# Decoder layer in one kernel: feed-forward weights copied six and four tiles ahead, and the first attention's output product split by batch on two array halves

## The chip, the cores and the metric

The kernel runs on one core of a Trainium2 chip. The metric is device time in microseconds (us) for one execution. Runs of this kernel spread over about 0.6%.

## The reference

One decoder layer, normalised after each part, over 32 sequences of 64 positions with 128 features, in float32. What matters here, cut down:

```python
x = layernorm(x + attn(x, Wq, Wk, Wv, Wo, rel_bias))      # 16 heads of 64, bias by distance; ends in attn @ Wo
x = layernorm(x + local_attn(x, ctx, ctx, mask, ...))     # 16 heads of 8, windows of 32, ends in x @ W_o.T
# feed-forward: one of 8 experts for each sequence, chosen from its last position
last = x[:, -1, :]
sel = argmax(softmax(gelu(last @ Wp1 + bp1) @ Wp2 + bp2))
h = gelu(einsum('bsh,bhf->bsf', x, W1[sel]) + b1[sel])
out = (einsum('bsf,bfh->bsh', h, W2[sel]) + b2[sel]) @ Wo + bo
x = layernorm(x + 0.3 * out)
```

## The kernel before, in words

The 2048 tokens are 16 tiles of 128 rows, two sequences each (rows 0 to 63 and 64 to 127). All engines' programs are written out by hand, in the order in which they run; semaphores join them. There is no scheduler.

**Attention.** `step(t, ...)` on each engine does tile t of the first attention and tile t-1 of the second, with projections of later tiles put in between as filling (`y_unit`, `v_unit`). On TensorE a step runs: transposes of the probabilities, scores of the next tile (L986), probabilities times values (L1105), transposes for the second attention (L951), the output product of the first attention (L1125: eight products over `at`, summed in one PSUM bank), then `pv2` (L1012), a filling unit, the transpose of the normalised tile x1 (L1132), a filling unit, the query product (L1135), and so on. ACT copies `at` out of PSUM in two pieces, one for each sequence (L361), and L1125 waits for both. From L1125 a chain leads over VectorE (residual `z1` L768, mean and variance, `x1` L781) and GpSimd (the power, L539) to L1132. Each float32 product of the program is two matmul instructions in the trace.

**Feed-forward.** The second layer's weights are multiplied by the output weights first, so that a tile needs an up product, a gelu and a down product. Each sequence has its own expert, so a tile has two sets of weights. They lie in one large array `w12`; `choose(t, e)` copies the set of one sequence into slot t % 8 of `wsel`, VectorE the first sequence's (L868, followed by the addition of its second bias, L870), ACT the second's (L446). The place comes from a register that `expert(t)` loads from `sel` (L864 on VectorE, L442 on ACT, L549 on GpSimd). GpSimd adds the second sequence's bias (L555). `up(t)` (L1234) waits for both copies and for the gelu that last read its PSUM bank; ACT's `gelus(t)` (L438) follows; `down(t)` (L1244, two halves of 64 columns) waits for the gelu; VectorE's `tile(t)` adds the residual (L887), makes copies for a later tile, takes mean and variance (L893, L898, L904), and scales the tile before it (L877), once GpSimd has its power (L562). TensorE runs `up(t + 3)`, `down(t)` for t from 4 on. The experts of the first 28 sequences are chosen (first routing) before the feed-forward begins, those of the last four (second routing, `route_...(1)`) after tile 15 has come through the second attention, between VectorE's tiles 3 and 4.

Of the kernel before, what the change touches and what calls it, by code (L numbers as in the profile page):

```python
# [28 lines left out]
B, S, D = 32, 64, 128  # L29
TOK = B * S  # L30
P = 128
NT = TOK // P
# [3 lines left out]
J = H // 2  # L36
# [32 lines left out]
def build(nc, din, out_dram):  # L69
    with ExitStack() as ctx:  # L70
# [8 lines left out]
        TR = ctx.enter_context(nc.psum_tensor("TR", [P, 2, 512], F32))  # L79
# [37 lines left out]
        wo = sb("wo", [P, J, D])  # L117
# [30 lines left out]
        at = sb("at", [P, J, 2, S])  # L148
# [131 lines left out]
        def _(act):  # L280
# [152 lines left out]
            def gelus(t):  # L433
                need(act, s["f_ps"], t - HB + 1)
                act.wait_ge(s["h_ps"], t + 1)
                for f in range(FC):
                    for b in range(2):
                        A(ht[:, t % HB, b, f, :], up_bank(t)[:, (b * FC + f) * P + b * S:(b * FC + f) * P + b * S + S],  # L438
                          ACT.Gelu, bias=wsel[:, t % WS, b, O_B1 + f:O_B1 + f + 1]).then_inc(s["h_sb"], 1)

            def expert(t):
                return act.value_load(sel[0:1, 2 * t + 1:2 * t + 2], min_val=0, max_val=(E - 1) * WEXP)  # L442

            def choose(t, e):
                need(act, s["f_ps"], t - WS + 1)
                A(wsel[:, t % WS, 1, :], w12[:, bass.ds(e, WSEL)], ACT.Copy).then_inc(s["wsel1_ok"], 1)  # L446
# [14 lines left out]
            pt2_out(NT - 1)  # L461
            gelus(1)
            choose(3, expert(3))
            gelus(2)
            choose(4, expert(4))
            ot_out(NT - 1)
            gelus(3)
            choose(5, expert(5))
            gelus(4)
            choose(6, expert(6))  # L470
            x2t_out(NT - 1, G[:, 1, :])
            gelus(5)
            route_gelu(1, AV[:, 0, :])
            nc.scalar.preload_act_table(ACT.Exp)
            choose(7, expert(7))
            route_exp(1)
            nc.scalar.preload_act_table(ACT.Gelu)
            for t in range(6, NT):
                if t + 2 < NT:
                    if t + 2 == NT - 2:  # L480
                        act.wait_ge(s["sel_ok"], 2)
                    e = expert(t + 2)
                gelus(t)
                if t + 2 < NT:
                    choose(t + 2, e)


        @block.gpsimd
# [105 lines left out]
        def _(dve):  # L594
# [268 lines left out]
            def expert(t):  # L863
                return dve.value_load(sel[0:1, 2 * t:2 * t + 1], min_val=0, max_val=(E - 1) * WEXP)  # L864

            def choose(t, e):
                need(dve, s["f_ps"], t - WS + 1)
                v.tensor_copy(wsel[:, t % WS, 0, :], w12[:, bass.ds(e, WSEL)]).then_inc(s["wsel0_ok"], 1)  # L868
                cols = slice(t * D, (t + 1) * D)
                v.tensor_tensor(x2[0:S, cols], x2[0:S, cols], w12[0:S, bass.ds(e + O_B2, D)], ALU.add  # L870
                                ).then_inc(s["b2_add0"], 1)
# [8 lines left out]
            def tile(t, ahead=None, e=None):  # L880

                c = t % 2
                dve.wait_ge(s["f_ps"], t + 1)
                dve.wait_ge(s["b2_add0"], t + 1)
                dve.wait_ge(s["b2_add1"], t + 1)
                cols = slice(t * D, (t + 1) * D)
                v.scalar_tensor_tensor(out=x2[:, cols], in0=SC[:, c, 0:D], scalar=0.3, in1=x2[:, cols],  # L887
                                       op0=ALU.mult, op1=ALU.add).then_inc(s["y3_ok"], 1)
                if ahead is not None:
                    choose(ahead, e)  # L890
                dve.wait_ge(s["y3_ok"], t + 1)
                apart(dve, s["wait_apart"])
                v.bn_stats(st3[:, :], x2[:, cols]).then_inc(s["st3_ok"], 1)  # L893
                if t:
                    scale(t - 1)
                dve.wait_ge(s["st3_ok"], t + 1)
                apart(dve, s["wait_apart"])
                v.bn_aggr(mv3[:, c, :], st3[:, :]).then_inc(s["mv3_ok"], 1)  # L898
                if ahead is not None and ahead + 1 < NT and t >= 4:
                    if ahead + 1 == NT - 2:  # L900
                        dve.wait_ge(s["sel_ok"], 2)
                    e = expert(ahead + 1)
                dve.wait_ge(s["mv3_ok"], t + 1)
                v.tensor_scalar(ve3[:, c:c + 1], mv3[:, c, 1:2], EPS, None, ALU.add).then_inc(s["ve3_ok"], 1)  # L904
                return e
# [13 lines left out]
            for t in range(2, 6):  # L919
                choose(t, expert(t))  # L920
            out_norm(NT - 1)
            tile(0)
            variance2(NT - 1, 1)
            tile(1, 6, expert(6))
            norm2(NT - 1)
            tile(2, 7, expert(7))
            tile(3)
            route_logits(1, AV[:, 0, :])
            route_probs(1)
            route_index(1)  # L930
            dve.wait_ge(s["x2_keep"], NT)
            e = expert(8)
            for t in range(4, NT):
                e = tile(t, t + 4 if t + 4 < NT else None, e)
            scale(NT - 1)


# [1 line left out]
        def _(pe):  # L939
# [114 lines left out]
            def step(t, odd, prev=True, nxt=True, fill=True, q=None, final=False):  # L1054
# [67 lines left out]
                    transposes(G, s2_block, free2, s["pt2_ps"])  # L1122
                pe.wait_ge(s["at_sb"], 2 * (t + 1))
                for j in range(J):
                    last = mm(TR[:, 0, 0:D], at[:, j, :, :].rearrange("p b q -> p (b q)"), wo[:, j, :],  # L1125
                              start=(j == 0), stop=(j == J - 1))
                last.then_inc(s["wo_ps"], 1)
                if prev:
                    pv2(t - 1, 1 - c)
# [98 lines left out]
            def up(t):  # L1228
                need(pe, s["h_sb"], 2 * FC * (up_before(t) + 1))
                for f in range(FC):  # L1230
                    for b in range(2):
                        if f == 0:
                            pe.wait_ge((s["wsel0_ok"], s["wsel1_ok"])[b], t + 1)
                        last = mm(up_bank(t)[:, (b * FC + f) * P:(b * FC + f + 1) * P],  # L1234
                                  wsel[:, t % WS, b, f * P:(f + 1) * P], x2t[:, t * P:(t + 1) * P],
                                  start=True, stop=True)
                last.then_inc(s["h_ps"], 1)

            def down(t):
                need(pe, s["y3_ok"], t - 1)  # L1240
                for f in range(FC):
                    pe.wait_ge(s["h_sb"], 2 * FC * t + 2 * f + 2)
                    for b in range(2):
                        last = mm(SC[b * S:(b + 1) * S, t % 2, 0:D], ht[:, t % HB, b, f, :],  # L1244
                                  wsel[:, t % WS, b, O_W2 + f * D:O_W2 + (f + 1) * D],
                                  start=(f == 0), stop=(f == FC - 1))
                last.then_inc(s["f_ps"], 1)
# [17 lines left out]
            out_product(NT - 1)  # L1265
            up(4)
            down(2)
            pe.wait_ge(s["x2_ok"], NT)
            nc.tensor.transpose(G[:, 1, 0:P], x2s[:, :], ident[:, :]).then_inc(s["x2t_ps"], 1)
            up(5)  # L1270
            down(3)
            pe.wait_ge(s["x2t_sb"], NT)
            route_hidden(1, AV[:, 0, :])
            route_logits(1, AV[:, 0, :])
# [58 lines left out]
```

## Time and profile before

| | |
|---|---|
| three timed runs | 355.14, 356.18 and 357.35 us, median 356.18 |
| the profiled execution | 355.02 us, its span 353.2 us |
| mean granted clock of TensorE | 0.967 of 2.4 GHz |
| TensorE matmul busy | 311.9 us, 88% of the span |
| VectorE busy | 253.8 us, 72% |
| ACT busy | 196.8 us, 56% |
| GpSimd busy | 122.6 us, 35% |
| L1125, 256 matmul instructions | 32.8 us busy |

Busy time counts instructions at work; matmuls overlap, so a busy TensorE is not one at its peak. Times inside the span are counted from its start; the attention steps reach to about 298 us, the feed-forward from there to the end. The span and the profiled execution's time differ by what lies around the program.

### The profile page before, as it was taken

Reading aid. Unit: us, or ns where it says so; the run is one execution under the profiler, and the core shown is the slowest. Engines: PE = TensorE matmul, PEld = TensorE weight load, DVE = VectorE, ACT = ScalarE, POOL = GpSimd, SP = SyncE. Lnnn points to the kernel's source line nnn. Section 1 sums busy time; section 2 is a strip of 40 time slices with the busy share of each in tenths; the row PEclk is TensorE's granted clock in tenths of the full one; section 3 lists DMA queues with packets and bytes.
Section 4 is the critical chain, followed back from the end, with each engine's and each line's share of the span. In section 5 each row is a group of like instructions: output and inputs, shape, how many; then the busy total and the mean of one; then the engine's idle time right before and its main releaser. Section 6 shows DMA issues by size and latency. Waiting matters only on the chain.

```text
span 353.2 us, 9878 instructions
## 1 busy us (share of the span) xinstructions
PE 311.9 (88%) x3546; PEld 248.3 (70%) x3546; DVE 253.8 (72%) x675; ACT 196.8 (56%) x428; POOL 122.6 (35%) x179
## 2 busy tenths in 40 slices
PE   6898899999999998999899999999998886976772
PEld 5867676878587767786877787678866674854551
DVE  0575487778877887788688868795979846655565
ACT  3466375646556556564656565565645365867440
POOL 3014325142605161525242423434242521233343
PEclk9699999999999999999999999999999999697898
DMA  6330061000100000010001000100003000000001
GB/s 210 98 110 17 0 161 32 17 0 19 32 15 14 22 15 9 15 30 15 0 15 30 15 0 15 30 15 0 15 15 121 0 4 0 2 9 22 23 26 45
DMA packets 18197, 10.84 MB, mean 31 GB/s; under 512 B 4544, under 2 KB 17984, under 8 KB 18176
## 3 DMA queue, kind: packets, MB, share of 16 engines
q1 hardware_dynamic: 17632, 10.09, 10.3%
q10 hardware_dynamic: 416, 0.29, 0.3%
q8 instruction: 12, 0.20, 0.2%
q0 software_dynamic: 128, 0.20, 0.2%
q14 instruction: 9, 0.07, 0.1%
HBM read 9.51 MB, written 1.06 MB: 30 GB/s over the span
## 4 chain that ended last, share of the span: by engine, by line
PE 34%; issue 28%; DVE 14%; POOL 10%; ACT 7%; DMA 2%; POOLq 2%; DVEq 1%; SPq 0%; ACTq 0%
PE AV L943 5%; PE TR L1125 5%; PE SC L1155 4%; PE AV L945 4%; PE AV L944 4%; POOL kbd L511 4%; POOL rs L539 2%; ACT at L361 2%; DMA w<-in_WqT 2%; DVE mx L649 2%; DVE s L607 2%; DVE s L654 2%; POOL x L555 2%; ACT Y L295 2%; DVE x L781 2%
## 5 line engine op out<-in xcount | busy, mean ns | idle before, releaser
L539 POOL TENSOR_TENSOR rs<-ve,half 128x1 f32<-128x1 f32 x16 | 8.8, 551 | 115.6 <-DVE ve L775 115.6
L520 POOL TENSOR_TENSOR p<-s,rc 128x512 f32<-128x512 f32 x32 | 33.4, 1045 | 38.0 <-DVE rc L632 37.9
L312 ACT ACTIVATE s<-s 128x512 f32<-128x512 f32 x32 | 20.1, 631 | 36.3 <-DVE s L654 36.3
L295 ACT ACTIVATE Y<-AV 128x512 f32<-128x512 f32 x48 | 28.3, 597 | 16.9 <-PE AV L945 15.7
L1125 PE MATMUL TR<-wo,at 128*128 128x128 f32 x256 | 32.8, 281 | 4.0 <-ACT at L361 3.4
L511 POOL TENSOR_TENSOR kbd<-ktb,headmask 128x512 f32<-128x512 f32 x32 | 32.7, 1045 | 8.3 <-ACT ktb L304 8.3
L1125 PEld LDWEIGHTS TR<-wo,at 128*128 128x128 f32 x256 | 29.8, 191 | 7.7 <-ACT at L361 7.7
L986 PE MATMUL SC<-Y,xts 128*64 128x256 f32 x256 | 31.4, 386 | 0.7 <-ACT Y L295 0.7
L1105 PEld LDWEIGHTS AV<-pt,V 64*64 64x64 f32 x1024 | 28.4, 134 | 4.6 <-issue 3.7
L1105 PE MATMUL AV<-pt,V 64*64 64x64 f32 x1024 | 30.5, 221 | 0.4 <-ACT x2t L326 0.4
L943 PE MATMUL AV<-xhi,mhi 128*128 128x256 f32 x96 | 30.8, 321 | 0.0
L643 DVE TENSOR_TENSOR s<-SC,maskadd 128x512 f32<-128x512 f32 x32 | 21.9, 688 | 10.6 <-PE SC L1155 10.6
L654 DVE TENSOR_TENSOR s<-s,mx 128x512 f32<-128x512 f32 x32 | 29.3, 921 | 0.0
L944 PE MATMUL AV<-xlo,mhi 128*128 128x256 f32 x96 | 27.3, 284 | 0.0
L376 ACT ACTIVATE x1t<-TR 128x128 f32<-128x128 f32 x16 | 4.4, 278 | 40.9 <-PE TR L1132 40.9
L945 PE MATMUL AV<-xhi,mlo 128*128 128x256 f32 x96 | 27.1, 283 | 0.0
L607 DVE TENSOR_TENSOR s<-SC,bias 128x512 f32<-128x512 f32 x32 | 22.0, 687 | 4.1 <-PE SC L986 3.7
L986 PEld LDWEIGHTS SC<-Y,xts 128*64 128x64 f32 x256 | 16.9, 136 | 10.5 <-issue 1.7
L943 PEld LDWEIGHTS AV<-xhi,mhi 128*128 128x128 f32 x96 | 18.8, 196 | 7.0 <-ACT Y L295 6.0
L626 DVE TENSOR_REDUCE sm<-s 128x8 f32<-128x512 f32 x32 | 21.7, 677 | 1.1 <-ACT s L308 1.1
L299 ACT ACTIVATE V<-AV 128x512 f32<-128x512 f32 x32 | 18.5, 597 | 6.1 <-PE AV L945 6.1
L951 PE MATMUL G<-ident,s 128*128 128x128 f32 x128 | 19.1, 292 | 2.8 <-ACT s L312 1.7
(155 smaller groups left out, 770.6 us busy)
## 6 DMA issues: line engine op xcount, KB each, us to landing
ctxt<-in_ctxT SPq DMA_DIRECT2D x8, 128.0 KB, 2.3
xk<-in_x SPq DMA_DIRECT2D x8, 128.0 KB, 2.1
w<-in_W SPq DMA_DIRECT2D x1, 1024.0 KB, 5.6
Y<-in_W2T SPq DMA_DIRECT2D x1, 1024.0 KB, 6.7
out_x<-x SPq DMA_DIRECT2D x16, 64.0 KB, 1.5
xt_in<-in_xTr SPq DMA_DIRECT2D x7, 128.0 KB, 2.5
xts<-in_xT SPq DMA_DIRECT2D x7, 128.0 KB, 2.3
w<-in_WkT SPq DMA_DIRECT2D x2, 256.0 KB, 4.3
```

The lines of the kernel that those rows point to most:

```text
L295: A(Y[:, :, u, :], y_bank(u).rearrange("p (a t) -> p a t", a=2), ACT.Copy).then_inc(s["y_sb"], 1)
L511: pl.tensor_tensor(kbd[:, b, :, :], ktb[:, b * S:(b + 1) * S].unsqueeze(1).broadcast_to([P, J, S]), headmask[:, :].unsqueeze(2).broadcast_ ...
L520: pl.tensor_tensor(p1[:, js, :, :].rearrange("p j b k -> p (j b) k"), s1[:, js, :, :].rearrange("p j b k -> p (j b) k"), rc1[:, js, :].rea ...
L607: v.tensor_tensor(s1[:, js, :, :], SC[:, hh, :].rearrange("p (j b k) -> p j b k", j=4, b=2), bias[:, js, :].unsqueeze(2).broadcast_to([P, ...
L643: v.tensor_tensor(s2[:, heads(hh), :], SC[:, hh, :].rearrange("p (h k) -> p h k", h=J), maskadd[:, bass.ds(t, 1), :].broadcast_to([P, J, S ...
L654: v.tensor_tensor(s2[:, heads(hh), :], s2[:, heads(hh), :], wide2(mx2, hh), ALU.subtract).then_inc(s["s2_sub"], 1)
L943: mm(out, lhi, rhi, start=True, stop=False)
L944: mm(out, lhi, rlo, start=False, stop=False)
L945: return mm(out, llo, rhi, start=False, stop=True)
L986: last = mm(dst[:, :, b, :], xts[:, c * P + b * S:c * P + (b + 1) * S], Y[:, par, 4 * hh:4 * hh + 4, c * P + b * S:c * P + (b + 1) * S], s ...
L1105: last = mm(AV[par * S:(par + 1) * S, b, j * S:(j + 1) * S], V[rows, c, h * HD:(h + 1) * HD], pt1[rows, j, par * S:(par + 1) * S], start=T ...
L1125: last = mm(TR[:, 0, 0:D], at[:, j, :, :].rearrange("p b q -> p (b q)"), wo[:, j, :], start=(j == 0), stop=(j == J - 1))
```

## The change

Four edits. VectorE copies the weights of tile t+6 in its tile t (before: t+4; tiles 0 and 3 had no copy), and loads the register for the next copy right behind the copy's addition instead of between L898 and L904. ACT copies those of tile t+4 behind the gelu of tile t (before: t+2). TensorE issues `up(5)` and `down(3)` ahead of the last transpose of `x2s` instead of behind it. And the output product of the first attention is issued as two products for each of the eight pieces, each with the 64 columns of one sequence, written to that sequence's 64 rows of the same PSUM bank.

```diff
@@ ACT
             choose(3, expert(3))
+            choose(4, expert(4))
             gelus(2)
-            choose(4, expert(4))
+            choose(5, expert(5))
             ot_out(NT - 1)
             gelus(3)
-            choose(5, expert(5))
+            choose(6, expert(6))
             gelus(4)
-            choose(6, expert(6))
+            choose(7, expert(7))
             x2t_out(NT - 1, G[:, 1, :])
             gelus(5)
             route_gelu(1, AV[:, 0, :])
             nc.scalar.preload_act_table(ACT.Exp)
-            choose(7, expert(7))
+            choose(8, expert(8))
             route_exp(1)
             nc.scalar.preload_act_table(ACT.Gelu)
+            choose(9, expert(9))
             for t in range(6, NT):
-                if t + 2 < NT:
-                    if t + 2 == NT - 2:
+                if t + 4 < NT:
+                    if t + 4 == NT - 2:
                         act.wait_ge(s["sel_ok"], 2)
-                    e = expert(t + 2)
+                    e = expert(t + 4)
                 gelus(t)
-                if t + 2 < NT:
-                    choose(t + 2, e)
+                if t + 4 < NT:
+                    choose(t + 4, e)
@@ VectorE, tile(t, ahead, e)
                 if ahead is not None:
                     choose(ahead, e)
+                if ahead is not None and ahead + 1 < NT and t >= 4:
+                    if ahead + 1 == NT - 2:
+                        dve.wait_ge(s["sel_ok"], 2)
+                    e = expert(ahead + 1)
                 dve.wait_ge(s["y3_ok"], t + 1)
...
                 v.bn_aggr(mv3[:, c, :], st3[:, :]).then_inc(s["mv3_ok"], 1)
-                if ahead is not None and ahead + 1 < NT and t >= 4:
-                    if ahead + 1 == NT - 2:
-                        dve.wait_ge(s["sel_ok"], 2)
-                    e = expert(ahead + 1)
                 dve.wait_ge(s["mv3_ok"], t + 1)
@@ VectorE, the feed-forward's tiles
-            tile(0)
+            tile(0, 6, expert(6))
             variance2(NT - 1, 1)
-            tile(1, 6, expert(6))
+            tile(1, 7, expert(7))
             norm2(NT - 1)
-            tile(2, 7, expert(7))
-            tile(3)
+            tile(2, 8, expert(8))
+            tile(3, 9, expert(9))
             route_logits(1, AV[:, 0, :])
...
-            e = expert(8)
+            e = expert(10)
             for t in range(4, NT):
-                e = tile(t, t + 4 if t + 4 < NT else None, e)
+                e = tile(t, t + 6 if t + 6 < NT else None, e)
@@ TensorE, step
                 for j in range(J):
-                    last = mm(TR[:, 0, 0:D], at[:, j, :, :].rearrange("p b q -> p (b q)"), wo[:, j, :],
-                              start=(j == 0), stop=(j == J - 1))
+                    for b in range(2):
+                        last = mm(TR[b * S:(b + 1) * S, 0, 0:D], at[:, j, b, :], wo[:, j, :],
+                                  start=(j == 0), stop=(j == J - 1))
                 last.then_inc(s["wo_ps"], 1)
@@ TensorE, the feed-forward
             up(4)
             down(2)
+            up(5)
+            down(3)
             pe.wait_ge(s["x2_ok"], NT)
             nc.tensor.transpose(G[:, 1, 0:P], x2s[:, :], ident[:, :]).then_inc(s["x2t_ps"], 1)
-            up(5)
-            down(3)
             pe.wait_ge(s["x2t_sb"], NT)
```

Line numbers in the changed kernel are two to five higher than before. VectorE in one tile from tile 4 on, before (L864 is the register load, L868 and L870 the copy and its addition, L904 the added epsilon):

```order
L887 SCALAR_TENSOR_TENSOR x<-SC,x 128x128
L868 ISA
L868 COPY wsel<-w 128x514
L870 ISA
L870 TENSOR_TENSOR x<-x,w 64x128
L893 BN_STATS st<-x 128x6
L877 TENSOR_SCALAR x<-x,mv,rs 128x128
L898 BN_AGGR mv<-st 128x2
L864 TENSOR_LOAD sel
L864 ISA x2
L904 TENSOR_SCALAR ve<-mv 128x1
```

and after:

```order
L889 SCALAR_TENSOR_TENSOR x<-SC,x 128x128
L870 ISA
L870 COPY wsel<-w 128x514
L872 ISA
L872 TENSOR_TENSOR x<-x,w 64x128
L866 TENSOR_LOAD sel
L866 ISA x2
L899 BN_STATS st<-x 128x6
L879 TENSOR_SCALAR x<-x,mv,rs 128x128
L904 BN_AGGR mv<-st 128x2
L906 TENSOR_SCALAR ve<-mv 128x1
```

The load has moved ahead of the statistics; the copy itself stands where it stood, but for a tile two later.

TensorE in one attention step, from the values product to `pv2` and the first filling, before and after:

```order
L1105 MATMUL AV<-pt,V 64x64 x32
L951 MATMUL G<-ident,s 128x128 x8
L1125 MATMUL TR<-wo,at 128x128 x8
L1012 MATMUL G<-vbd,pt 64x18 x16
L943 MATMUL AV<-wvhi,xhi 128x512
```

```order
L1107 MATMUL AV<-pt,V 64x64 x32
L953 MATMUL G<-ident,s 128x128 x8
L1128 MATMUL TR<-wo,at 64x128 x16
L1014 MATMUL G<-vbd,pt 64x18 x16
L945 MATMUL AV<-wvhi,xhi 128x512
```

Sixteen products of 64 rows of output stand in place of eight of 128; nothing else moves.

ACT behind the gelu of tile 5, up to the copy that follows the gelu of tile 6, before and after (L336 and L341 belong to the second routing):

```order
L336 ACTIVATE gp<-AV,bp 128x4
L474 ACT_TABLE_LOAD
L442 TENSOR_LOAD sel
L442 ISA x2
L446 ISA
L446 ACTIVATE wsel<-w 128x514
L341 ACTIVATE pexp<-lg,lm 4x8
L477 ACT_TABLE_LOAD
L442 TENSOR_LOAD sel
L442 ISA x2
L438 ACTIVATE ht<-G,wsel 128x64 x4
L446 ISA
```

```order
L475 ACT_TABLE_LOAD
L442 TENSOR_LOAD sel
L442 ISA x2
L446 ISA
L446 ACTIVATE wsel<-w 128x514
L341 ACTIVATE pexp<-lg,lm 4x8
L478 ACT_TABLE_LOAD
L442 TENSOR_LOAD sel
L442 ISA x2
L446 ISA
L446 ACTIVATE wsel<-w 128x514
L442 TENSOR_LOAD sel
```

A second copy (for tile 9) now stands between the last table load and the gelu of tile 6.

## Rows read from the trace of the kernel before

**Rows 1.** The profile page, its first line and the lines of its chain.

```profile
span 353.2 us, 9878 instructions
...
PE AV L943 5%; PE TR L1125 5%; PE SC L1155 4%; PE AV L945 4%; PE AV L944 4%; POOL kbd L511 4%; POOL rs L539 2%; ACT at L361 2%; DMA w<-in_WqT 2%; DVE mx L649 2%; DVE s L607 2%; DVE s L654 2%; POOL x L555 2%; ACT Y L295 2%; DVE x L781 2%
```

**Rows 2.** Waits, 70:280: waiter <- waited for: us in total, times, longest.

```profile
PE TR L1132 <- DVE x L781: 4.2, 12, 0.4
...
PE TR L1125 <- ACT at L361: 1.9, 6, 0.3
```

**Rows 3.** Timeline, TensorE, attention: start us, us, engine, line, operation, count, idle.

```profile
170.30 2.05 PE L1125 MATMUL TR<-wo,at 128*128 128x128 f32 x16 [0.32 <-ACT at L361]
172.28 1.11 PE L1012 MATMUL G<-vbd,pt 128*64 128x18 f32 x32
...
175.57 0.38 PE L1135 MATMUL TR<-x1t,xwq 128*128 128x128 f32 x2
175.79 0.27 PE L1018 MATMUL G<-ident,on 128*128 128x128 f32 x1
...
182.10 1.95 PE L986 MATMUL SC<-Y,xts 128*64 128x256 f32 x16
```

**Rows 4.** Timeline, all engines, feed-forward tile 8 and the start of 9.

```profile
334.65 0.29 DVE L887 SCALAR_TENSOR_TENSOR x<-SC,x 128x128 f32<-128x128 f32 x1 [0.29 <-PE SC L1244]
334.86 0.42 DVE L868 COPY wsel<-w 128x514 f32 x1
334.92 0.65 ACT L446 ACTIVATE wsel<-w 128x514 f32 x1
335.20 0.27 DVE L870 TENSOR_TENSOR x<-x,w 64x128 f32<-64x128 f32 x1
...
335.43 1.13 PE L1234 MATMUL TR<-x2t,wsel 128*128 128x128 f32 x8 [0.82 <-DVE wsel L868]
...
335.85 0.17 DVE L898 BATCH_NORM_AGGREGATE mv<-st 128x2 f32<-128x6 f32 x1
336.48 0.15 DVE L904 TENSOR_SCALAR ve<-mv 128x1 f32<-128x1 f32 x1 [0.47 <-DVE mv L898]
...
336.49 0.66 PE L1244 MATMUL SC<-wsel,ht 128*64 128x128 f32 x8
...
336.94 0.93 ACT L438 ACTIVATE ht<-TR,wsel 128x64 f32<-128x64 f32 x4 [1.37 <-PE TR L1234]
337.19 0.29 DVE L887 SCALAR_TENSOR_TENSOR x<-SC,x 128x128 f32<-128x128 f32 x1 [0.56 <-PE SC L1244]
...
337.73 0.54 DVE L870 TENSOR_TENSOR x<-x,w 64x128 f32<-64x128 f32 x1
```

**Rows 5.** Timeline, the same engines, around the second routing.

```profile
317.60 0.15 DVE L904 TENSOR_SCALAR ve<-mv 128x1 f32<-128x1 f32 x1
317.71 0.29 DVE L887 SCALAR_TENSOR_TENSOR x<-SC,x 128x128 f32<-128x128 f32 x1
317.98 0.55 POOL L562 TENSOR_TENSOR rs<-ve,half 128x1 f32<-128x1 f32 x1 [0.18 <-POOL x L555]
...
322.04 0.29 DVE L887 SCALAR_TENSOR_TENSOR x<-SC,x 128x128 f32<-128x128 f32 x1 [0.59 <-issue]
```

**Rows 6.** Line L864: duration ns min/median/max, first and last start.

```profile
L864 DVEq TENSOR_LOAD <-sel x16: 303/309/548, 297.8 to 340.9; - x16
```

**Rows 7.** Timeline, VectorE, the last tiles.

```profile
346.03 0.29 DVE L887 SCALAR_TENSOR_TENSOR x<-SC,x 128x128 f32<-128x128 f32 x1
...
348.76 0.29 DVE L887 SCALAR_TENSOR_TENSOR x<-SC,x 128x128 f32<-128x128 f32 x1
```

**Rows 8.** Timeline; windows, whose third figure from the end is granted clock.

```profile
326.43 2.05 PE L1234 MATMUL TR<-x2t,wsel 128*128 128x128 f32 x8 [0.82 <-DVE wsel L868]
...
328.41 1.12 PE L1244 MATMUL SC<-wsel,ht 128*64 128x128 f32 x8
...
327.00:328.00 1.00, 1.00 (x6) 1.00 (x6) 0.17 (x2) 0.00 (x0) 0.29 (x1) 0.50 0.02 7
```

## The prediction

> **What bounds the kernel now.** I read the page first. Its chain that ended last gives no line more than 5%, and the output product of the first attention, L1125, is one of the largest [rows 1]: nothing single holds the span, so each of the two places that the change touches has to be read in its own stretch.
>
> *The attention steps* (16, up to about 298 us). In the view of waits over 70 to 280 us the matmul queue waits very little; what it waits for is the short normalisation before L1132 and ACT's copy of `at` before L1125, a few tenths at most each time [rows 2]. TensorE's own order sets the pace here, with a short detour from L1125 over VectorE and GpSimd to L1132 in every step. So a shorter L1125 comes through in full, as z, x1, L1132 and all that follow start from its end; what is saved only after its end does not, because L1132 waits for x1 all the same.
>
> *The feed-forward* (about 298 us to the end). In the timeline of one warm tile [rows 4] there is a ring: the residual sum of tile t (L887, 334.65), behind it on VectorE the copy of weights for tile t+4 (L868, 334.86 + 0.42 = 335.28), behind that the up product of t+4 (L1234, 335.43), behind that in TensorE's order the down product of t+1 (L1244, 336.49), and then the residual sum of t+1 (337.19). Once round is 337.19 - 334.65 = 2.54 us, and no engine is full in it. ACT's copy (334.92 + 0.65) lands in time for a later tile, so the ring goes over VectorE's copy alone.
>
> **The change, part by part.**
>
> *1. The split product.* Per step L1125 issues 16 instructions in 2.05 us [rows 3]; afterwards 32, each 64 columns of weights wide with the same 128 columns streamed, alternating between the two halves of the array. Three prices. L986 runs that form (128 rows, 64 columns, halves taking turns) with 16 instructions of 256 columns in 1.95 us [rows 3]: the same streamed columns as 32 of 128, with the last one shorter, so 1.90. L1244 is exactly the new form, 8 in 0.66 us [rows 4]; four times that is 2.64, but it counts start and run-out four times. If the halves did not overlap, a second 16 at L1125's own pace would come on top, about 1.77 (2.05 less one run-out of 0.28). I take 1.90, from the row with the same amount of streaming: 0.15 less per step, 16 x 0.15 = **2.4 us**. The bounds: 0.59 more per step by L1244 (+9.4 in all), and on the other side what the next sentences allow.
>
> The row L1135 shows 0.22 us from its start to the next product, which has the same form (175.57 to 175.79), 0.11 for each of its two instructions and nothing else; from L1125 to L1012, which has 64-column weights, it is 1.98 for 16, 0.2 more than 16 x 0.11 [rows 3]. After the change L1125 and L1012 have the same form, and that 0.2 moves to L1125's front, where the queue mostly waits for `at` anyway. If it counted, it would be worth up to 15 x 0.2 = 3.0 more; I count nothing, since L1132 behind it waits for x1, which hangs on L1125's end. The Trainium skill has a rule for this step, in TensorEngine Tiling (Array Packing), section Key Properties: a change of tiling mode drains TensorE. By that rule alone the sum would be 3.0 lower; the waits at L1132 [rows 2] say that it is not.
>
> *2. The copies six and four tiles ahead.* In tile t VectorE now copies for t+6, so the up product of t+4 finds its weights two tiles old: the ring is open. The next limit is the fullest engine per tile. TensorE takes 1.06 for up (335.43 to 336.49) and 0.66 for down, 1.7. ACT: 0.93 + 0.65 = 1.6. VectorE: from L887 to L904 1.83 with the 0.47 hole before L904 in it, and 0.12 to the next tile [rows 4]. That hole is the register load of the next copy's address (L864: 0.31 for the load alone [rows 6]) which the sequencer does between L898 and L904. The change puts it behind the copy and the addition and ahead of the statistics. There it can hide under the addition of 0.27 at best wholly, at worst not at all, so VectorE's tile is 1.83 - 0.47 + 0.12 = 1.48 plus 0 to 0.47; I take 0.35, as the addition alone covers little of it: **1.85 us**. VectorE is the next bound.
>
> *3. The start of that stretch.* Tile 3 now carries a register load ahead of L887 and a copy with its addition. The load adds about 0.6 (the 0.47 hole and the 0.11 from L904 to L887 that no longer covers it); copy and addition add 0.34 + 0.27 (334.86 to 335.20, and its row [rows 4]). Against this, tile 3's scaling waits before for GpSimd's power, which ends at 317.98 + 0.55 = 318.53, 0.8 behind L887 [rows 5]; about 0.4 of the 1.2 falls into that. So the second routing and the first tile behind it (322.04 before [rows 5]) come **0.8 later**, bounds 0.3 and 1.2. The copy added to tile 0 sits in front of a wait for TensorE and costs nothing; without that cover it would be 0.6. ACT's copies for 4 and 9 stand one place earlier; the one for 9 delays the gelu of tile 6 by its 0.65, which VectorE's later start covers.
>
> *4. Up 5 and down 3 ahead of the last transpose.* TensorE reaches the second routing product about 1 us earlier, but VectorE's logits wait for VectorE's own tile 3. Worth nothing here; if it made the transpose wait, 0.1.
>
> *The sum of the feed-forward.* Tile 4's residual sum at 322.04 + 0.8 = 322.85; six tiles with a copy at 1.85: tile 10 at 333.95; five more without one. Those are in the trace: 346.03 to 348.76 for two, 1.4 each [rows 7]: tile 15 at 340.95. From there to the end of the span it is 353.2 - 348.76 = 4.44 as before [rows 1, 7]: 345.4, that is **7.8 us less**.
>
> The whole: the profiled execution took 355.02 us; 355.0 - 2.4 - 7.8 = 344.8. The three timed runs of before have their median 1.2 above that execution (and their fastest 0.1 above it), so I put 0.5 on it: **345.3 us**.
>
> **The rivals.**
> - *VectorE is slower than its sum* (chance 0.27). Where GpSimd's addition falls on VectorE's, the latter takes 0.54 instead of 0.27 (337.73 [rows 4]); with a denser VectorE this can be every tile, 6 x 0.27 = 1.6. And TensorE's granted clock can fall to 0.50 of 2.4 GHz, which is its 1.2 GHz level, as it did after an idle stretch behind the second routing: then a tile needs 1.98 for up and 1.12 for down [rows 8], 3.1 against 1.85, over the two tiles of such a stretch 2.5, most of it covered by TensorE's lead. For it: both are in the trace of before. Against: TensorE waits less at that place than before. Both together: 345.3 + 1.6 + 1 = 348.
> - *It goes better* (0.08): the load is hidden wholly, 6 x 0.35 = 2.1, and the 0.2 per step counts in part: 342.
> - *The change doesn't open the ring* (0.06): another wait holds the up product where the copy did. ACT's copy four ahead is behind the gelu in ACT's order, and the gelu behind its up product; if that closed a ring of the same length, only the 2.4 would be left: 353. Against it: ACT is done with its part in 1.6 of 2.54 us.
> - *The halves take turns with start and run-out* (0.04): 2.64 per step, the bound by L1244: 345.3 + 2.4 + 9.4 = 357. Against it: L986.
> - *The halves do not overlap* (0.05, the other side): each weight half is loaded and streamed alone; 32 at L1125's pace cost 1.77 more per step, 28.3 in all: 345.3 + 2.4 + 28.3 = 376, slower. It decides from the point where a step's product costs (356.2 - 347.7) / 16 = 0.53 more than before, 2.6 us, as the feed-forward's gain is then used up. Against it: L986 and L1244 both alternate between halves in one PSUM bank, and L1244's 8 in 0.66 are 0.08 each, run-out included, below L1125's 0.13. The Trainium skill, in TensorE: Matmul & The Clock Gate, Part 3 (The mechanism), says that a weight load overlaps matmuls in flight only where the row groups differ; both halves use all 128 rows, so by it the loads would not be hidden here and this rival would hold. The trace disagrees so far as its rows go: 0.08 per instruction leaves no room for a load and a stream one after the other at L1125's pace.
>
> **How the numbers follow.** The forecast has 0.50; its own range is 343 to 347.5 (register load 0 to 0.47 over six tiles, start 0.3 to 1.2, half a microsecond either way for runs). 80% needs the slower VectorE case as well, and the lower edge some of the better one: 342.5 to 350. Left out are most of the ring that stays shut, both slow products and the edges. A measurement of this kernel tells a change of about 1% from none, 3.6 us. Faster by over 1%: forecast, slower VectorE, better, and a little of the shut ring, 0.87. Within 1%: the rest of that, and the product at 2.64, 0.08. Slower by over 1%: 0.05.
>
> **What would show it.** In the profile after: 32 instructions of the split product in 1.9 us in each step, and L1132 still behind x1; the up product released no longer by VectorE's copy; residual sums 1.85 apart in tiles 4 to 10 and 1.4 after; VectorE with no 0.47 hole before the added epsilon; the first residual sum behind the second routing 0.8 later than the attention's gain puts it. The prediction is wrong if the product takes over 2.05, if the up product still starts right behind a copy, or if tiles 4 to 10 keep 2.5 us.

## The result and the profile after

| | before | after |
|---|---|---|
| timed runs, median (range) | 356.19 us (4 on the same chip) | **346.2 us** (345.3 to 347.33, 4) |
| ratio, with its 95% interval | 1 | **0.974** (0.970 to 0.978) |
| profiled execution, its span | 355.02, 353.2 us | 346.4, 344.6 us |
| mean granted clock of TensorE | 0.967 | 0.967 |

Here and below, a ratio leaves out the runs in which the chip was disturbed, while a median and a range count every run.

The page of the changed kernel, its span, the busy times, and the group of the split product (busy us, mean ns of one, idle before it):

```profile
span 344.6 us, 10390 instructions
PE 307.0 (89%) x3802; PEld 245.0 (71%) x3802; DVE 253.9 (74%) x675; ACT 195.9 (57%) x428; POOL 121.5 (35%) x179
...
L1128 PE MATMUL TR<-wo,at 128*64 128x128 f32 x512 | 31.5, 276 | 4.0 <-ACT at L361 3.4
```

VectorE's busy time is unchanged; TensorE's is 4.9 us less, 1.3 of it in the split product (31.5 us against 32.8). Most of what went is waiting. The 8.6 us of span split up as follows (start times of the output products and of VectorE's residual sums, which are L887 before and L889 after):

| stretch | before | after | difference |
|---|---|---|---|
| start of the program to the first output product | 34.63 | 34.23 | -0.40 |
| first to last output product (15 steps) | 251.97 | 250.95 | -1.02 |
| last output product to residual sum of tile 2 | 28.43 | 28.38 | -0.05 |
| tiles 2 to 4 (second routing) | 7.01 | 8.14 | +1.13 |
| tiles 4 to 15 | 26.72 | 18.43 | -8.29 |
| tile 15 to the end | 4.44 | 4.47 | +0.03 |

The first line is not the change: in these traces that product starts anywhere between 32.8 and 34.9 us.

**The attention step.** TensorE's timeline (start, us, engine, line, operation, count, idle before it), the same step as in [rows 3]:

```profile
169.28 1.97 PE L1128 MATMUL TR<-wo,at 128*64 128x128 f32 x32 [0.32 <-ACT at L361]
171.08 1.06 PE L1014 MATMUL G<-vbd,pt 128*64 128x18 f32 x32
...
173.61 0.33 PE L1135 MATMUL TR<-ident,x 128*128 128x128 f32 x1 [0.56 <-DVE x L783]
```

And the view of waits over 70 to 280 us, the line that answers to L1132 in [rows 2]:

```profile
PE TR L1135 <- DVE x L783: 6.2, 12, 0.6
```

The product takes 1.97 where it took 2.05. `pv2` starts 1.80 behind the product's start instead of 1.98, so TensorE is 0.18 ahead there; but the transpose L1135 waits for x1 as before, and longer: 6.2 in 12 waits, 4.2 before, which is 0.17 more each time. Only the 0.08 at the product's own end reaches the next step (1.02 over 15 steps is 0.07 each).

**A tile of the feed-forward.** The timeline of tile 6 and the start of tile 7, all engines, which answers to [rows 4]:

```profile
325.71 0.29 DVE L889 SCALAR_TENSOR_TENSOR x<-SC,x 128x128 f32<-128x128 f32 x1
...
325.92 0.42 DVE L870 COPY wsel<-w 128x514 f32 x1
...
326.06 0.66 PE L1247 MATMUL SC<-wsel,ht 128*64 128x128 f32 x8 [0.44 <-DVE x L889]
326.25 0.28 DVE L872 TENSOR_TENSOR x<-x,w 64x128 f32<-64x128 f32 x1
...
326.65 1.16 PE L1237 MATMUL TR<-x2t,wsel 128*128 128x128 f32 x8
326.75 0.29 DVE L899 BATCH_NORM_STATS2 st<-x 128x6 f32<-128x128 f32 x1 [0.22 <-issue]
...
327.42 0.15 DVE L906 TENSOR_SCALAR ve<-mv 128x1 f32<-128x1 f32 x1
327.53 0.29 DVE L889 SCALAR_TENSOR_TENSOR x<-SC,x 128x128 f32<-128x128 f32 x1
```

The up product L1237 has no copy as its releaser any more, and VectorE's residual sums have no wait for TensorE: now TensorE's down product waits for VectorE's residual sum. The hole of 0.47 ahead of the added epsilon is gone (L906 follows at once), and 0.22 of it has come back ahead of the statistics, behind the moved register load. A tile, counted from its residual sum to the next one, takes 327.53 - 325.71 = 1.82.

**Around the second routing** (tile 2, tile 3, tile 4), the answer to [rows 5]:

```profile
313.56 0.29 DVE L889 SCALAR_TENSOR_TENSOR x<-SC,x 128x128 f32<-128x128 f32 x1 [0.42 <-issue]
...
316.87 0.29 DVE L889 SCALAR_TENSOR_TENSOR x<-SC,x 128x128 f32<-128x128 f32 x1 [0.60 <-POOL x L557]
317.08 0.42 DVE L870 COPY wsel<-w 128x514 f32 x1
317.31 0.50 POOL L557 TENSOR_TENSOR x<-x,w 64x128 f32<-64x128 f32 x1 [0.26 <-POOL rs L564]
317.42 0.54 DVE L872 TENSOR_TENSOR x<-x,w 64x128 f32<-64x128 f32 x1
...
319.58 0.45 POOL L557 TENSOR_TENSOR x<-x,w 64x128 f32<-64x128 f32 x1 [0.26 <-POOL rs L564]
319.67 0.39 DVE L721 TENSOR_SCALAR prob<-pexp,lr 4x8 f32<-4x8 f32 x1
...
321.70 0.29 DVE L889 SCALAR_TENSOR_TENSOR x<-SC,x 128x128 f32<-128x128 f32 x1 [0.59 <-issue]
```

From tile 2 to 3 it is 3.31 (2.68 before), the idle 0.60 of the register load being new (the view names GpSimd's addition as its releaser, but that one had ended by 316.33; without the load, in e9 below, the idle is gone); from 3 to 4 it is 4.83 (4.33), with a copy and an addition more. Twice an operation of VectorE is longer than elsewhere where GpSimd's addition runs at the same time: the addition L872 with 0.54 (0.28 in tile 6), and the routing's L721 with 0.39 (0.22 in the kernel before). Both begin about 0.1 behind GpSimd's addition. The kernel before shows the same: its L870 takes 0.54 at 337.73, where GpSimd's addition had begun 0.21 earlier (337.52), and 0.27 at 335.20, where it began 0.06 later (335.26).

### The profile page after: what moved, and what is told of

Its sections match the earlier page's. It is cut to its first block, busy times and chain, and to the rows that moved or that the text cites. A ratio compares the mean times of both kernels' runs of the same rounds, so it can differ in the third digit from the quotient of the medians.

```text
span 344.6 us, 10390 instructions
## 1 busy us (share of the span) xinstructions
PE 307.0 (89%) x3802; PEld 245.0 (71%) x3802; DVE 253.9 (74%) x675; ACT 195.9 (57%) x428; POOL 121.5 (35%) x179
## 4 chain that ended last, share of the span: by engine, by line
PE 35%; issue 27%; DVE 15%; POOL 10%; ACT 7%; DMA 2%; POOLq 2%; DVEq 1%; SPq 0%; ACTq 0%
PE AV L945 5%; PE TR L1128 5%; PE SC L1158 5%; PE AV L947 4%; PE AV L946 4%; POOL kbd L513 4%; POOL rs L541 2%; DMA w<-in_WqT 2%; ACT at L361 2%; DVE mx L651 2%; DVE s L609 2%; DVE s L656 2%; POOL x L557 2%; DVE x L783 2%; PE TR L1135 1%
## 5 line engine op out<-in xcount | busy, mean ns | idle before, releaser
L1128 PE MATMUL TR<-wo,at 128*64 128x128 f32 x512 | 31.5, 276 | 4.0 <-ACT at L361 3.4
L1128 PEld LDWEIGHTS TR<-wo,at 128*64 128x64 f32 x512 | 27.6, 137 | 7.7 <-ACT at L361 7.7
```

Source lines behind the costliest of these rows:

```text
L1128: last = mm(TR[b * S:(b + 1) * S, 0, 0:D], at[:, j, b, :], wo[:, j, :], start=(j == 0), stop=(j == J - 1))
```

## The experiments

Each profile below is set against the profile of the change in the same units: starts of output products and of residual sums. The timed runs of one kernel spread by more than most of these edits are worth, so what is worth under 1% is read from these spacings. A spacing is called by the tile that it starts with: tile 5 is the time from the residual sum of tile 5 to that of tile 6.

### The split alone: e1

The kernel before with only this edit:

```diff
-                    last = mm(TR[:, 0, 0:D], at[:, j, :, :].rearrange("p b q -> p (b q)"), wo[:, j, :],
-                              start=(j == 0), stop=(j == J - 1))
+                    for b in range(2):
+                        last = mm(TR[b * S:(b + 1) * S, 0, 0:D], at[:, j, b, :], wo[:, j, :],
+                                  start=(j == 0), stop=(j == J - 1))
```

> The kernel before with the split output product alone. Theory A (the split and the copies are two separate gains; the split is worth what the start of the first copy of feed-forward weights gained between the two traces, 1.5 us): span 353.2 - 1.5 = 351.7, the product 1.97 us a step, residual sums of the feed-forward 2.54 apart as before. Rival (the split brings nothing by itself, and the 1.5 came from elsewhere): 353.2. Rival (it brings more, as the next product's 0.2 counts too): 351.7 - 2 = 349.7 or below.

Measured: 354.99 us against 354.16 for before, ratio 0.9998 (0.9972 to 1.0023). In its trace the product takes 1.97, and the first to the last product 251.15 (251.97 before): 0.8 us. So the split is worth about 1 us, too little for these runs to show; the 1.5 expected had 0.4 in it that belongs to the start of the program. Its feed-forward is the ring in its clean form, since TensorE's granted clock was 1.0 (the 2.4 GHz level) throughout tiles 4 to 15 here:

```profile
331.23 0.29 DVE L887 SCALAR_TENSOR_TENSOR x<-SC,x 128x128 f32<-128x128 f32 x1 [0.29 <-PE SC L1245]
331.44 0.42 DVE L868 COPY wsel<-w 128x514 f32 x1
332.00 1.13 PE L1235 MATMUL TR<-x2t,wsel 128*128 128x128 f32 x8 [0.82 <-DVE wsel L868]
333.06 0.66 PE L1245 MATMUL SC<-wsel,ht 128*64 128x128 f32 x8
...
333.77 0.29 DVE L887 SCALAR_TENSOR_TENSOR x<-SC,x 128x128 f32<-128x128 f32 x1 [0.56 <-PE SC L1245]
```

Every tile with a copy takes 2.54, tiles 4 to 15 24.26. The profiled execution of before had 26.72 there, because tiles 4 and 5 took 3.61 and 3.92 at a granted clock of 0.50 [rows 8]:

```profile
325.65 0.29 DVE L887 SCALAR_TENSOR_TENSOR x<-SC,x 128x128 f32<-128x128 f32 x1 [1.63 <-PE SC L1244]
...
329.57 0.29 DVE L887 SCALAR_TENSOR_TENSOR x<-SC,x 128x128 f32<-128x128 f32 x1 [1.94 <-PE SC L1244]
```

So of the 8.29 that tiles 4 to 15 gained, 5.83 is the ring at full clock (24.26 - 18.43) and 2.46 is the low clock that the ring had let through.

### The feed-forward alone: e2

The changed kernel with the output product of before put back (the diff of e1 the other way round).

> The change without the split (copies, register load and TensorE's order of the feed-forward changed). Theory A: 344.6 + 1.5 = 346.1 span, first weight copy of the feed-forward where it was before, 298.6, residual sums 1.8 apart in tiles 4 to 10. Rival (the two parts need each other): gain well under 7 us.

Measured: 348.56 us (348.18 to 349.37), ratio 0.9835 (0.9796 to 0.9874); span 346.3. Products 2.05, first to last 252.18; residual sums 1.82, 2.19, 1.83, 1.84, 1.82, 1.72 apart, tiles 4 to 15 18.46. The whole gain in the feed-forward is there without the split, and the products lose the 1.2 that the split gives. The span is 1.7 above that of the change: these 1.2 and another 0.7 in the last output product, which ran partly at the low clock here and took 2.75, less 0.3 at the start.

### Is it the alternation of the halves? e3

```diff
-                for j in range(J):
-                    for b in range(2):
+                for b in range(2):
+                    for j in range(J):
```

The same 32 instructions, first all of one half, then all of the other.

> The change with the split product's loops swapped: all eight pieces of the first half, then all eight of the second, so that consecutive products no longer alternate between the halves of the array. If the overlap comes from alternating halves, each instruction costs what one of 128 columns does, 32 x 0.107 + 0.28 = 3.7 us a step against 1.97, 16 x 1.7 = 27 more: span about 372. If a 64-column product is quick by itself, whatever stands beside it: 1.97 and 344.6.

Measured: 370.33 us (367.96, 372.69), ratio 1.044 (1.037 to 1.051). One product in its timeline, in the three pieces into which the view cuts it (between them stand the first instructions of `pv2`):

```profile
161.72 3.00 PE L1128 MATMUL TR<-wo,at 128*64 128x128 f32 x29
...
164.56 0.38 PE L1128 MATMUL TR<-wo,at 128*64 128x128 f32 x2
...
164.78 0.27 PE L1128 MATMUL TR<-wo,at 128*64 128x128 f32 x1
```

From 161.72 to 165.05 it is 3.33, 1.36 more than alternating; 16 times that is 21.8, and the spans differ by 366.1 - 344.6 = 21.5. Less the last run-out, an instruction costs (3.33 - 0.28)/31 = 0.098 in turn and (1.97 - 0.28)/31 = 0.055 alternating; 0.107 had been expected in turn. The split pays only in the order in which neighbours in the queue go to different halves; in the other order it is the rival that ends slower.

That other order also makes neighbours add to the same 64 rows of PSUM, and no run separates this from the half of the array. Against it speaks that adding costs nothing at full width: the transposes of the same step, each written to a place of its own, take (1.09 - 0.27)/7 = 0.117 an instruction, and the product of before, which adds eight times to one place, (2.05 - 0.28)/15 = 0.118.

```profile
160.53 1.09 PE L953 MATMUL G<-ident,s 128*128 128x128 f32 x8
```

### Which part opened the ring? e6 and e7

VectorE's copies back to four ahead, the rest of the change kept (e6):

```diff
-            tile(0, 6, expert(6))
+            tile(0)
...
-            tile(1, 7, expert(7))
+            tile(1, 6, expert(6))
...
-            tile(2, 8, expert(8))
-            tile(3, 9, expert(9))
+            tile(2, 7, expert(7))
+            tile(3)
...
-                e = tile(t, t + 6 if t + 6 < NT else None, e)
+                e = tile(t, t + 4 if t + 4 < NT else None, e)
```

> The change with VectorE's copies four ahead again (ACT stays four ahead, register load and TensorE's order as changed). Theory A (VectorE's copy closes the ring): residual sums of the warm tiles 2.5 apart again, the second routing about 1.2 earlier, span about 344.6 + 11 x 0.7 - 1.2 = 351, less by what the moved register load gives. Rival (ACT's copies held the up products): tiles stay near 1.8, span 344 to 345.

Measured: 354.91 us, ratio 1.0001 (0.9964 to 1.0037), the whole gain gone. Its timeline has the ring again:

```profile
333.63 0.67 DVE L870 COPY wsel<-w 128x514 f32 x1
...
334.44 1.13 PE L1237 MATMUL TR<-x2t,wsel 128*128 128x128 f32 x8 [1.07 <-DVE wsel L870]
...
336.20 0.29 DVE L889 SCALAR_TENSOR_TENSOR x<-SC,x 128x128 f32<-128x128 f32 x1 [0.95 <-PE SC L1247]
```

Residual sums are 2.54 to 2.78 apart at full clock; tiles 4 to 6 fell into a low clock, as two tiles had in the kernel before, and took 3.47, 3.92 and 3.92. The copy shown takes 0.67 instead of 0.42 (GpSimd's addition had begun 0.03 earlier), and in the ring that is paid in full: 2.78 for that tile.

ACT's copies back to two ahead, VectorE's left at six (e7): in ACT's program `choose(t + 4)` becomes `choose(t + 2)` again, with the order before it as in the kernel before.

> The change with ACT's copies two ahead as before (VectorE six ahead). Theory A (VectorE's copy closed the ring, ACT's is only needed around the second routing): up 8 about 3 us later, as its copy stands behind the gelu of tile 6 again, then tiles at 1.7 to 1.85; the last residual sum 0.3 to 1.5 us later, counted from the first. Rival (ACT's copies opened the ring): tiles near 2.5, 7 us later.

Measured: 349.73 us (348.48, 350.99), ratio 0.984 (0.978 to 0.990). The tiles right behind the second routing are slow, 2.74, 2.46 and 1.95 where the change has 1.82, 2.19 and 1.82, and from tile 7 on all is as in the change; tiles 4 to 15 take 19.78, 1.35 more. Where it waits:

```profile
325.34 1.25 PE L1235 MATMUL TR<-x2t,wsel 128*128 128x128 f32 x6 [2.27 <-ACT wsel L446]
```

ACT is busy with the routing's exponential and its table loads there, and a copy made two tiles ahead comes late. So the ring went over VectorE's copy, and ACT's two further tiles are worth about 1.3 us, once. Some of the 1.35 is the clock: it was 0.50 at 326 to 329, where the down product takes 1.12. Counted from the first residual sum, the last one is 2.7 later than in the change, more than the 1.5 allowed; the other 1.4 stands ahead of tile 1 and is again the low clock, as e8 shows next.

### The order on TensorE: e8

`up(5)` and `down(3)` back behind the last transpose of `x2s`.

> The change with up 5 and down 3 behind the last transpose again. Theory A (VectorE's own tile 3 sets the second routing): the second routing product 1 us later, the residual sum of tile 4 within 0.1 us of the change's. Rival (the order carries a part of the gain): tile 4 up to 1 us later.

Measured: 348.66 us (347.95, 349.38), ratio 0.981 (0.976 to 0.986), span 347.6. The spacings are those of the change: 3.34 and 4.81 from tile 2 to 4 (3.31 and 4.83), 18.43 from 4 to 15 (18.43). The second routing product (L1033) starts 1.39 behind tile 2's residual sum instead of 0.33, as expected, and that reaches nothing. The move is worth nothing here. The longer span comes from before that place, where the program is the same. Windows of this run and, below, of the change (PE, PEld, DVE, ACT, POOL busy; the granted clock is the third figure from the end):

```profile
299.00:302.00 3.00, 2.00 (x10) 1.73 (x9) 2.61 (x8) 2.40 (x3) 1.59 (x1) 0.50 0.01 3
...
305.00:308.00 3.00, 3.00 (x30) 2.73 (x30) 0.72 (x3) 0.95 (x2) 0.00 (x0) 0.50 0.00 0
308.00:311.00 3.00, 3.00 (x17) 2.54 (x17) 1.36 (x6) 1.72 (x6) 0.28 (x1) 0.50 0.00 0
```

```profile
299.00:302.00 3.00, 2.43 (x12) 2.14 (x11) 2.99 (x8) 2.27 (x4) 1.39 (x1) 0.50 0.01 3
...
305.00:308.00 3.00, 3.00 (x46) 2.68 (x43) 1.32 (x6) 2.55 (x9) 0.00 (x0) 1.00 0.00 0
```

In both, TensorE waited 2.31 for the first choice of experts, and the clock fell to 0.50 (its 1.2 GHz level) about the end of that wait. In the change the clock was back by 305, here only by 312, and the first two residual sums came 2.1 and 3.4 later, counted from the last output product. e7 shows the same (24.3 instead of 22.2 to the first sum, then 5.29 instead of 3.89). Why the low stretch was twice as long in these two runs is not shown.

### The register load: e4 and e5

Back between the aggregate and the added epsilon (e4), and one place further, behind the statistics (e5). The edit of e4:

```diff
                     choose(ahead, e)
-                if ahead is not None and ahead + 1 < NT and t >= 4:
-                    if ahead + 1 == NT - 2:
-                        dve.wait_ge(s["sel_ok"], 2)
-                    e = expert(ahead + 1)
...
                 v.bn_aggr(mv3[:, c, :], st3[:, :]).then_inc(s["mv3_ok"], 1)
+                if ahead is not None and ahead + 1 < NT and t >= 4:
+                    if ahead + 1 == NT - 2:
+                        dve.wait_ge(s["sel_ok"], 2)
+                    e = expert(ahead + 1)
```

> The change with the register load back between the aggregate and the added epsilon. Theory A (VectorE is the bound in tiles 4 to 9 and the load's place sets its tile): residual sums 1.9 to 1.95 apart instead of 1.82, up to 0.8 us longer in all. Rival (TensorE, at 1.65 to 1.85 a tile with its waits, is the bound): 1.82 stays.

Measured: spacings 1.97, 2.33, 1.96, 1.99, 1.97; tiles 4 to 15 19.16, 0.73 more than the change (timed 346.98, ratio 0.978, 0.975 to 0.981). Its timeline has the hole back ahead of the epsilon, 0.47 in tiles 4 and 5 and about half as long from tile 6 on, behind a scaling that takes 0.54 (0.33 in the change):

```profile
329.56 0.54 DVE L879 TENSOR_SCALAR x<-x,mv,rs 128x128 f32<-128x128 f32 x1
330.02 0.17 DVE L900 BATCH_NORM_AGGREGATE mv<-st 128x2 f32<-128x6 f32 x1
330.46 0.15 DVE L906 TENSOR_SCALAR ve<-mv 128x1 f32<-128x1 f32 x1 [0.27 <-DVE mv L900]
```

e5, the same lines put behind `v.bn_stats(...)` instead:

> The change with the register load one instruction later, behind the statistics, so that copy, addition and statistics cover it. Theory A: the hole of 0.22 us ahead of the statistics goes, residual sums about 1.6 apart in tiles 4 to 10, 1.3 us less in all, and 0.6 less for tile 5's hole. Rival (TensorE or ACT bound next): 1.7 or more.

Measured: spacings 1.69, 2.05, 1.70, 1.71, 1.68; tiles 4 to 15 17.80, 0.63 less (timed 348.39, ratio 0.982, 0.978 to 0.986, which can't tell it from the change; in its trace the last output product ran at the low clock and took 3.54). Its up products on TensorE:

```profile
328.25 1.16 PE L1237 MATMUL G<-x2t,wsel 128*128 128x128 f32 x8
...
329.93 1.16 PE L1237 MATMUL TR<-x2t,wsel 128*128 128x128 f32 x8
```

They are 1.68 apart, which is up and down back to back: TensorE has no gap left, and that is the 1.7 worked out from [rows 4]. VectorE waits for nothing from another engine in these tiles either, so both are at 1.7 now, and the 1.6 expected was not to be had.

This run also had a granted clock of 0.50 from 324 to 327, behind a stretch (320 to 323) with TensorE busy for 2.02 of 3.00, and its tiles there took 1.69, 2.05 and 1.70, as in e9 below, where it was 1.00. In the change itself it was 0.50 from 315 to 318, behind a stretch with TensorE busy for 1.52 of 3.00, and the spacings 3.31 and 4.83 there are those of e2 (3.33, 4.82), where it stayed at 1.00. So with the ring open a low clock in these two places cost nothing; in the kernel before, in tiles 4 and 5, it had cost 2.5.

### Tile 3 relieved: e9, and e12 against the change

e5, and the copy for tile 9 moved from tile 3 into tile 2:

```diff
+                if also is not None:
+                    choose(also, expert(also))
...
-            tile(2, 8, expert(8))
-            tile(3, 9, expert(9))
+            tile(2, 8, expert(8), also=9)
+            tile(3)
```

> As the run before, and VectorE makes the copies for tiles 8 and 9 both in its tile 2, where it waits 1.07 us for GpSimd's power, instead of one in tile 2 and one in tile 3. Theory A (the copy and its register load in tile 3 are what delays the second routing by 1.2 us): the residual sum of tile 4 about 1 us earlier, 1 us less than the run before in all. Rival (GpSimd's chain holds tile 3 anyway): no change.

Measured: 345.37 us (344.89 to 346.89), ratio 0.974 (0.970 to 0.978). The timeline of tiles 2 and 3:

```profile
313.91 0.29 DVE L889 SCALAR_TENSOR_TENSOR x<-SC,x 128x128 f32<-128x128 f32 x1 [0.42 <-issue]
...
314.92 0.60 DVE L870 COPY wsel<-w 128x514 f32 x1 [0.20 <-issue]
315.45 0.30 DVE L872 TENSOR_TENSOR x<-x,w 64x128 f32<-64x128 f32 x1
...
316.59 0.29 DVE L889 SCALAR_TENSOR_TENSOR x<-SC,x 128x128 f32<-128x128 f32 x1
...
320.91 0.29 DVE L889 SCALAR_TENSOR_TENSOR x<-SC,x 128x128 f32<-128x128 f32 x1 [0.60 <-issue]
```

(These lines are of e12, the same kernel.) Tile 2 waits for GpSimd's power anyway, and the second copy fits into that wait: 2.68 and 4.32, as in the kernel before. All of the 1.13 is back, and tiles 2 to 15 take 24.81 instead of 26.57. The two were then timed on one chip in five rounds.

> The changed kernel beside the faster variant, to compare the two on one chip. Expected 8.6 us of span below before.

> The variant with both copies in tile 2 and the register load behind the statistics. By the residual sums (tile 2 to tile 15 in 24.8 instead of 26.6 us) 1.8 us below the changed kernel. Rival (start of the program and TensorE's clock vary by more, so the gain is not to be seen in timed runs): intervals overlap.

Measured: the change 346.43 us (345.33 to 350.61), ratio 0.978 (0.973 to 0.983); e12 344.29 (343.86 to 346.73), ratio 0.970 (0.966 to 0.973). Tiles 2 to 15 give 1.76 between them, the medians 2.1, and the intervals just part. e12 is the fastest version found.

The change once more, in three rounds on another chip:

> The changed kernel once more, beside the next three. Theory A (split 1.0 to 1.1 us in all, 0.07 a step; the rest from the copies; VectorE sets the tiles) puts it 1.1 us, 0.3%, below the copies without the split. The rival (the two help each other) puts it 3 us below.

Measured: 348.33 us, of four runs 346.05, 346.06, 350.6 and 350.82; ratio 0.984 (0.977 to 0.992); its traced run has the spacings of the change (tiles 4 to 15 18.42). The runs of the change part by their mean granted clock: at 0.967 to 0.972 they took 345.3 to 347.3, at 0.963 348.7, at 0.954 350.6 to 350.8. With e8's trace the likely cause is a longer low stretch before tile 0; the runs at 0.954 were not traced, so that is not shown for them.

## Why the prediction held, and where its terms were off

The forecast was 345.3 us with a range of 342.5 to 350; measured were 346.2, and 346.4 and 348.3 in the repeats. The cause forecast is the one found, but two terms of its sum had the wrong size, and part of the closeness is luck. By its terms the profiled execution would have taken 344.8; it took 346.4, since the split gave 1.4 less and the feed-forward 0.6 less than forecast, and 0.4 at the start that belongs to no edit made up for some of it. The 0.5 added for the median of the timed runs hid another part: after the change the median lies 0.2 below the profiled execution, not above it.

- **The split product, mis-sized.** 1.90 was taken from L986, 1.97 was measured in all 16 steps. An instruction of 128 columns costs 0.055, whereas half of one of L986's 256 columns is 0.052 ((1.95 - 0.39)/15/2); over 31 that is the difference. So 0.07 to 0.08 per step instead of 0.15, 1.0 us in the profile instead of 2.4. The row with the same streaming was the right one to take: L1244's 2.64 was far off, and so was the 3.82 without overlap. The rule cited from the Trainium skill, TensorE: Matmul & The Clock Gate, Part 3 (The mechanism), would have made this product slower; the trace disagrees, with 0.055 per instruction when halves that use all 128 rows alternate, and e3's 0.098 when they don't.
- **The change of form, half the size.** `pv2` starts 0.18 sooner, but 0.08 of that is the shorter product itself, so 0.10 per step came free with the change of form, where 0.2 had been read from L1125. The transpose waited 0.56 instead of 0.40, and so it was worth nothing, as forecast: x1's chain decides. The rule of the Trainium skill, TensorEngine Tiling (Array Packing), section Key Properties, is that a change of tiling mode drains the engine. The trace agrees with it by these 0.10.
- **The ring, as forecast.** It opened; the up product's releaser went; VectorE became the bound with 1.82 (forecast 1.85), and TensorE's floor of 1.68 is just behind it (e5). From the start of the copy's addition to that of the statistics it is 0.50 instead of 0.19, so the moved register load costs 0.31 a tile, against 0.35 forecast. One tile of the six is off: tile 5 took 2.19, with a hole of 0.59 ahead of its statistics in place of 0.22, in the repeats and in e2, e3 and e8 alike. The load itself takes no longer there (0.315); tile 5 is the longest in e4 and e5 too, and no run shows why. Tile 4 to 10 came to 11.22 (forecast 11.1), 10 to 15 to 7.21 (7.0).
- **The second routing, mis-sized within its bounds.** Tile 4 came 1.13 later, against 0.8 (0.3 to 1.2). The register load's 0.6 was right (0.63). Copy and addition were put at 0.61, less 0.4 of cover; they measured 0.34 + 0.54, and the logits' start is 1.74 behind tile 3's residual sum instead of 1.40 before, so 0.5 of their 0.88 was covered; 0.27 of the 0.88 is the addition's clash with GpSimd's. L721's clash adds 0.17. That is the clash that the first rival had placed in the warm tiles, where it met no copy's addition in the change.
- **TensorE's order and ACT's copies.** The order was worth 0, as said (e8). ACT's copies were put at nothing; e7 gives them up to 1.35, once, behind the routing. The forecast had left that gain unnamed, since it costed all four edits together there.
- **The clock.** The forecast sum took the profiled execution of before with its two slow tiles, 2.5 us, and let them go with the ring, without saying so. That came out, and it is in part luck, as the sum does not argue it: 2.5 of its 7.8 hang on it. e5 shows why it came out: with TensorE's products ahead of VectorE a low clock over two tiles is hidden. At full clock the ring itself was worth 5.8.

So 2.4 + 7.8 was measured as 1.0 + 7.2.

## What to carry to other kernels

Look for the ring before the busy share: no engine was above 70% in a warm tile of 2.54, and one copy made two tiles earlier took 0.7 off each. Prefetching further opens it as far as the next engine's own sum, and gives slack that also hides a low clock; put the new work where its engine waits already (tile 2), not ahead of a serial chain (tile 3). On an array in two halves, alternate them instruction by instruction: the same 32 instructions cost 1.97 so and 3.33 one half after the other.

## What was not expected of the hardware

- The gain of the split is small though the halves do overlap: eight products with 128 columns of weights take 2.05, the sixteen half products 1.97.
- The hole that a register load by VectorE's sequencer leaves depends on its place: 0.47 ahead of the epsilon, 0.26 to 0.30 there in most tiles in which the scaling is stretched (e4), 0.22 behind the addition, and 0.08 in most tiles behind the statistics (e5). That the work queued ahead of it is what hides it is argued from these places.
- With the same instructions up to there, TensorE stayed at the low clock for 7 us in one run and for nearly 14 in another (change, e8); that moved the second residual sum by 3.4 us, more than several of the edits measured here.
